# The 7x7 stage's normalisation, divided between ScalarE and VectorE

## The chip, the cores and the metric

The kernel runs on one core of one Trainium2 chip. The engines that matter here are TensorE (PE: the matrix products), VectorE (DVE), ScalarE (ACT) and SyncE (SP: it issues the transfers); GpSimd (POOL) only clears memory ahead of this stage. Each runs its own queue in order, and they meet at semaphores. The metric is the time of one execution in microseconds of device time; lower is better. It comes as a median of runs, beside one execution taken with the hardware profiler.

## The reference, cut to what matters

Four layers follow one another on x of 8 x 64 x 256 x 256 values in fp32; each normalises x in groups of two channels, applies a mixer, and adds the result to x. The change lies in the third:

```python
def _L2_conv_ref(x, kernel):
    kflip = jnp.flip(kernel, axis=(0, 1))
    w = jnp.tile(kflip[None, None], (c, 1, 1, 1))
    y = lax.conv_general_dilated(x, w, window_strides=(1, 1), padding='SAME', feature_group_count=c, ...)
    return y * jnp.tanh(jax.nn.softplus(y))
...
x = x + _L2_conv_ref(_gn(x), L2_conv_kernel)
```

So: normalise, convolve each channel with one and the same 7x7 kernel, multiply the result y by tanh(log(1 + exp(y))), add to x. The statistics of the new x are gathered on the way for the next layer.

## The kernel before, in words

`depthwise_mish` does this stage. An image (8 of them) is cut into NT = 8 tiles of CT = 8 channels. The tile lies in two sets of 64 partitions (q = 0 and 1), each with four channels, as two pairs (d = 0 and 1). The rows of the picture lie along the partitions, 64 at a time with a halo: blocks v = 0 to 3 of 1024 values a partition, and a shorter fifth one, the tail, of 512. So a tile has NBL = 5 blocks and an image has 40; a block has the number `at` in its image. Below, "full block" is v < 4.

The convolution is 7 banded matrix products (one for each kernel column) for each quarter of the output. The pair d = 0 is multiplied from its own set's partitions. The pair d = 1 is normalised across: it is written to the other set's partitions of `padded`, so that the four quarters of TensorE have work at the same time. `padded` (two of them, a tile each) holds the normalised tile with three empty columns at either side of a row.

`normalise(b, t)` on ScalarE writes it all, in six instructions: two over 128 partitions for the pairs on their own partitions (line 1117: 2048 values a partition; line 1119: 256 of the tail), and four over 64 partitions for the pairs that go across (lines 1123 and 1125, once for each q). It waits until tile t is in memory and until the products of tile t - 2, which had the same buffer, are done.

Blocks are gated in batches of two, 20 to an image, numbered k. Two tiles take five batches, which then repeat; in the five, the tail of the first tile is in batch 2 and that of the second in batch 4, and a tile's first block is in batches 0 and 2. For batch k:
- ScalarE: if a tile t begins in the batch, normalise tile t + 1; then exp of each block's sums out of PSUM (line 1145), Ln over the whole batch (1147), Tanh over the whole batch (1149). Ln and Tanh have a table load each ahead of them.
- VectorE: `cap` (1222), a min on each block between exp and Ln; after Tanh the product of sums and gate (1230), which frees the block's PSUM bank; the caps of batch k + 1; then for each block of k the addition to x (1238) and the statistics (1242, 1244, 1249 to 1251).
- TensorE: there are four PSUM banks (`SLOTS_PS`), so block `at` waits for the product of block `at - 4`, and a tile's first block for `normalised`.

The orders are written out by hand. ScalarE's and SyncE's programs are written through `images`: the first image, a loop over the six middle ones, the last image. TensorE's and VectorE's are one loop over eight images. SyncE loads three tiles ahead.

Of the kernel before, what the change touches and what calls it, by code (L numbers as in the profile page):

```python
# [8 lines left out]
ALU = mybir.AluOpType  # L9
ACT = mybir.ActivationFunctionType  # L10


C, H, W = 64, 256, 256
P = 128
# [5 lines left out]
NT = C // CT  # L20
# [907 lines left out]
KR = KS // 2  # L928
# [25 lines left out]
def depthwise_mish(nc, x, y, consts, kernel_all, stats_dram, moments, B):  # L954
# [5 lines left out]
    NS = 4  # L960
    NV = 4
    NBL = NV + 1
    HB = 64
    HT = 32
    TAIL = H - HT
    TILES = 4
    SLOTS_PS = 4
    CAP = float(np.exp(20.0))
    with Stage(nc, "dw") as s:
        x_tile = [s.sbuf(f"x{i}", [P, NV, 4, W]) for i in range(NS)]  # L970
# [24 lines left out]
        may_load = s.sem("may_load")  # L995
        may_store = s.sem("may_store")
        may_normalise = s.sem("may_normalise")
        may_multiply = s.sem("may_multiply")
        may_gate = s.sem("may_gate")
        may_aggregate = s.sem("may_aggregate")  # L1000
# [106 lines left out]
        def _(act):  # L1107
# [3 lines left out]
            def normalise(b, t):  # L1111
                i, n = t % 2, t % NS
                act.wait_ge(x_loaded[n], b * (TRANSFERS * NT // NS) + TRANSFERS * (t // NS) + TRANSFERS)

                act.wait_ge(conv_done, (b * NT + t + 1) * (NBL * TILES))
                nc.scalar.sem_inc(may_normalise, 1)
                nc.scalar.activation(padded[i][:, :, 0:2, KR:KR + W], x_tile[n][:, :, 0:2, :], ACT.Identity,
                                     scale=norm[:, b, t, 0, 0:1], bias=norm[:, b, t, 0, 1:2])
                nc.scalar.activation(padded_tail[i][:, 0, KR:KR + W], x_tail[n][:, 0, :], ACT.Identity,
                                     scale=norm_tail[:, b, t, 0:1], bias=norm_tail[:, b, t, 1:2])  # L1120
                for q in range(2):
                    own, other = slice(HB * q, HB * q + HB), slice(HB - HB * q, P - HB * q)
                    nc.scalar.activation(padded[i][other, :, 2:4, KR:KR + W], x_tile[n][own, :, 2:4, :], ACT.Identity,
                                         scale=norm[own, b, t, 1, 0:1], bias=norm[own, b, t, 1, 1:2])
                    last = nc.scalar.activation(padded_tail[i][other, 1, KR:KR + W], x_tail[n][own, 1, :], ACT.Identity,
                                                scale=norm_tail[own, b, t, 0:1], bias=norm_tail[own, b, t, 1:2])
                last.then_inc(normalised, 1)

            normalise(0, 0)

# [23 lines left out]
        def _(pe):  # L1154
            nc.tensor.sem_inc(conv_done, 2 * NBL * TILES)
            pe.wait_ge(bands_ready, 1)
            with pe.Fori(0, B) as b:
                for t in range(NT):
                    i = t % 2
                    pe.wait_ge(normalised, b * NT + t + 1)  # L1160
                    for v in range(NBL):
                        at = t * NBL + v
                        pe.wait_ge(product_ready, b * (NT * NBL) + at + 1)
# [19 lines left out]
        def _(dve):  # L1183
# [37 lines left out]
                    dve.wait_ge(exp_ready, b * (NT * NBL) + 2 * k + i + 1)  # L1221
                    nc.vector.tensor_scalar(top, top, CAP, None, ALU.min).then_inc(cap_ready, 1)

            with dve.Fori(0, B) as b:
                cap(b, 0)
                for k in range(BATCHES):
                    dve.wait_ge(tanh_ready, b * BATCHES + k + 1)
                    for i, (t, v) in enumerate(blocks_of(k)):
                        top = gate_of(k, i, v)
# [4 lines left out]
                    for i, (t, v) in enumerate(blocks_of(k)):  # L1234
# [8 lines left out]
                        else:  # L1243
# [3 lines left out]
                            for d in range(2):  # L1247
                                g = t * 2 + d
                                nc.vector.bn_aggr(image_moments[:, 0, g, :], stats[:, d, 0:1, :])
                                nc.vector.bn_aggr(image_moments[:, 1, g, :], stats[:, d, 1:NV, :])  # L1250
                                last = nc.vector.bn_aggr(image_moments[:, 2, g, :], stats_tail[:, :, :])
                last.then_inc(aggregated, 1)
                dve.wait_ge(aggregated, b + 1)
                for part in range(HALO_PARTS):
                    nc.vector.tensor_copy(mo[:, part, b, :, :], image_moments[:, part, :, :])


def mish_constants():
# [741 lines left out]
```

## Time and profile before

| | us |
|---|---|
| median of 3 runs | 16447.11 |
| lowest, highest | 16445.22, 16448.65 |
| the profiled execution | 16435.79 |
| its span | 16433.2 |
| the 7x7 stage's matrix products in it, first to last | 3393 to 5260 |
| all TensorE busy | 14761.1 (90%) |
| all VectorE busy | 11756.3 (72%) |
| all ScalarE busy | 8705.5 (53%) |

The profiled execution was 11.3 us under the median, and its span is 2.6 us shorter than its time. In the trace a matrix product over 64 x 512 stands as two records, so a full block has 56 records and not 28. Matmuls are pipelined: the length of a row of them runs some 0.2 us past the point at which the next row begins, so the time that a block takes is read from start to start. "Idle before" is the idle time of that engine ahead of the row, with what ended it. The 7x7 stage is 11% of the time; the rest of the program isn't touched.

### The profile page before, as it was taken

What the parts mean: (1) busy time and instruction counts of PE and PEld (TensorE: products, weight loads), DVE (VectorE), ACT (ScalarE), POOL (GpSimd) and SP (SyncE); (2) the same over time, 40 slices, a digit from 0 to 9 for tenths busy, and PEclk for the clock granted to TensorE, in tenths of its full rate; (3) what the DMA queues carried; (4) which work ended last, traced back from release to release, by engine and by line L of the source; (5) the groups of instructions that cost most, each with busy time, mean ns of one, the idle gap of its engine ahead of it and who ended that gap; (6) DMA issues with size and microseconds to landing.
All of it is one profiled execution on the core that took longest, in us unless ns stands there. A gap on an engine that the chain in (4) does not pass through costs nothing.

```text
span 16433.2 us, 765019 instructions
## 1 busy us (share of the span) xinstructions
PE 14761.1 (90%) x346258; PEld 9084.1 (55%) x346258; DVE 11756.3 (72%) x12554; ACT 8705.5 (53%) x10416; POOL 143.8 (1%) x155
## 2 busy tenths in 40 slices
PE   9889799989997899998998898999989899899988
PEld 9855455534443555555555555555555555555555
DVE  5578455556666677777777777777777777777777
ACT  1111111169997555555565555555555555555555
POOL 0011000000000000000000000000000000000000
PEclk9899899999998999999999999999999999999999
DMA  6599677767775111111111111111111111111111
GB/s 209 182 314 364 156 173 175 171 134 157 155 154 128 30 42 41 39 42 38 41 39 42 38 42 38 42 38 42 38 42 39 41 38 42 40 41 42 38 42 36
DMA packets 1566913, 1457.12 MB, mean 89 GB/s; under 512 B 639076, under 2 KB 1509044, under 8 KB 1553588
## 3 DMA queue, kind: packets, MB, share of 16 engines
q1 hardware_dynamic: 1528628, 1269.99, 32.0%
q0 software_dynamic: 35072, 138.42, 2.4%
q8 instruction: 2733, 44.78, 1.1%
q14 instruction: 480, 3.93, 0.1%
HBM read 867.04 MB, written 541.08 MB: 86 GB/s over the span
## 4 chain that ended last, share of the span: by engine, by line
PE 50%; ACT 8%; issue 8%; DVE 2%; ACTq 0%; DMA 0%; DVEq 0%; SPq 0%
PE l_ps_conv L1553 30%; PE l_ps_x L1540 9%; ACT l_grid L1715 5%; PE l_ps_y L1530 3%; PE l_ps_conv L1564 3%; PE l_ps_conv L1570 2%; PE l_ps_x L1511 2%; ACT l_spectrum L1696 1%; ACT l_gated L1745 1%; DVE l_x_res L1862 1%; DVE l_acc L1846 1%; PE l_ps_x L1530 1%; DVE l_wide L1827 0%; PE l_ps_y L1540 0%; PE l_ps_x L1522 0%
## 5 line engine op out<-in xcount | busy, mean ns | idle before, releaser
L1846 DVE SCALAR_TENSOR_TENSOR l_acc<-l_grid,l_w_dw,l_acc 128x1024 f32<-128x1024 f32 x4096 | 5231.2, 1282 | 91.7
L1553 PE MATMUL l_ps_conv<-l_grid,l_diag 32*32 32x512 f32 x147456 | 5070.7, 599 | 124.6 <-issue 66.1
L1553 PEld LDWEIGHTS l_ps_conv<-l_grid,l_diag 32*32 32x32 f32 x147456 | 2990.3, 103 | 2037.1 <-issue 998.6
L1827 DVE TENSOR_TENSOR l_wide<-l_wide,l_gain 128x1536 f32<-128x1536 f32 x1024 | 1753.7, 1753 | 835.6 <-ACT l_wide L1706 817.0
L1540 PE MATMUL l_ps_x<-l_to_pixel,l_wide 64*64 64x64 f32 x81920 | 1602.0, 222 | 727.1 <-ACT l_grid L1715 498.6
L1540 PEld LDWEIGHTS l_ps_x<-l_to_pixel,l_wide 64*64 64x64 f32 x81920 | 1414.4, 135 | 1459.4 <-issue 1449.6
L1715 ACT ACTIVATE l_grid<-l_ps_x 128x512 f32<-128x512 f32 x2560 | 1518.1, 652 | 927.6 <-PE l_ps_x L1540 921.7
L1745 ACT ACTIVATE l_gated<-l_ps_conv 128x512 f32<-128x512 f32 x1024 | 556.0, 595 | 2326.7 <-PE l_ps_conv L1553 2242.7
L1172 PE MATMUL dw_ps<-dw_padded,dw_band 64*64 64x512 f32 x14336 | 1586.9, 594 | 130.4 <-DVE dw_gate L1230 60.1
L1530 PE MATMUL l_ps_y<-l_w_in,l_spectrum 64*128 64x384 f32 x7168 | 1631.8, 529 | 26.4 <-ACT l_grid L1715 12.8
L851 PE MATMUL dil_ps<-dil_normed,dil_taps 64*32 64x512 f32 (+1 forms) x25200 | 1535.6, 596 | 112.1 <-ACT dil_normed L824 96.9
L1706 ACT ACTIVATE l_wide<-l_ps_y 128x768 f32<-128x768 f32 x1792 | 1448.6, 808 | 20.7 <-PE l_ps_y L1530 18.7
L851 PEld LDWEIGHTS dil_ps<-dil_normed,dil_taps 64*32 64x32 f32 x25200 | 849.0, 106 | 798.5 <-issue 684.3
L1172 PEld LDWEIGHTS dw_ps<-dw_padded,dw_band 64*64 64x64 f32 x14336 | 637.8, 133 | 1040.1 <-issue 1036.4
L1836 DVE TENSOR_TENSOR l_gated<-l_gated,l_ps_conv 128x512 f32<-128x512 f32 x1024 | 657.7, 684 | 755.0 <-ACT l_gated L1745 751.8
L1862 DVE TENSOR_TENSOR l_x_res<-l_ps_conv,l_x_res 128x1024 f32<-128x1024 f32 x256 | 313.5, 1225 | 967.1 <-PE l_ps_conv L1570 967.1
L824 ACT ACTIVATE dil_normed<-dil_raw,dil_norm_of 128x1024 f32<-128x1024 f32 (+3 forms) x80 | 265.2, 3373 | 1323.0 <-DMA dil_raw<-x 1019.5
L897 DVE SCALAR_TENSOR_TENSOR dil_raw<-dil_ps,dil_bias,dil_raw 128x512 f32<-128x512 f32 x560 | 420.4, 751 | 745.5 <-PE dil_ps L851 745.5
L1530 PEld LDWEIGHTS l_ps_y<-l_w_in,l_spectrum 64*128 64x128 f32 x7168 | 569.8, 186 | 234.0 <-issue 89.3
L1756 ACT ACTIVATE l_acc<-l_grid,l_zero,l_w_dw 128x1024 f32<-128x1024 f32 x512 | 634.7, 1240 | 36.0 <-DVE l_product L1854 6.8
L1770 ACT ACTIVATE l_product<-l_acc 64x1024 f32<-64x1024 f32 x256 | 270.4, 1056 | 723.3 <-DVE l_acc L1846 723.3
L1854 DVE TENSOR_TENSOR l_product<-l_product,l_acc 64x1024 f32<-64x1024 f32 x512 | 622.5, 1216 | 20.7
(134 smaller groups left out, 13902.5 us busy)
## 6 DMA issues: line engine op xcount, KB each, us to landing
fwd_x<-in_x SPq DMA_DIRECT2D x128, 1024.0 KB, 7.6
inv_x<-in_x SPq DMA_DIRECT2D x128, 1024.0 KB, 13.8
x<-inv_x POOLq DMA_DIRECT2D x128, 1024.0 KB, 9.2
dw_x<-x SPq DMA_DIRECT2D x512, 256.0 KB, 5.1
l_x_in<-x SPq DMA_DIRECT2D x512, 256.0 KB, 5.0
l_x_res<-x SPq DMA_DIRECT2D x512, 256.0 KB
out_y<-l_x_res SPq DMA_DIRECT2D x512, 256.0 KB, 3.6
x<-dw_x SPq DMA_DIRECT2D x384, 224.0 KB
```

What stands on the lines that cost most here:

```text
L851: last = nc.tensor.matmul(ps[m % NPS][32 * j:32 * j + 32, f0 - c0:f1 - c0, :], taps[64 * h:64 * h + 64, g, kw, 32 * j:32 * j + 32], normed ...
L1172: last = nc.tensor.matmul(bank[out:out + HB, d, :, :], band[rows, kw, :], padded[i][rows, v, 2 * d:2 * d + 2, kw:kw + W], start=(kw == 0), ...
L1530: nc.tensor.matmul(ps[:, f, 0:CIN], spectrum[f * C:(f + 1) * C, k, j, :, :].rearrange("p a b -> p (a b)"), w_in_s[f * C:(f + 1) * C, :], s ...
L1540: last = nc.tensor.matmul(ps[h * C:(h + 1) * C, p, at:at + PX], wide[k][p * PX:(p + 1) * PX, f, j, ct * P + h * C:ct * P + (h + 1) * C], t ...
L1553: last = nc.tensor.matmul(ps_conv[jp, g, :, :], diag[gp, ct, t, :], grid[i][gp, ct, 2 * j + kh:2 * j + kh + 2, kw:kw + W], start=(t == 0), ...
L1706: nc.scalar.activation(wide[k][:, :, j, :], ps[:, :, 0:CIN], ACT.Copy).then_inc(wide_ready, 1)
L1715: last = nc.scalar.activation(patches(i, k, ct, p), ps[:, p, :].rearrange("p (j r c) -> p j r c", r=PATCH, c=PATCH), ACT.Copy)
L1745: nc.scalar.activation(gated[i % 2][ct][:, a, :, :], ps_conv[:, a, :, :], ACT.Gelu).then_inc(gelu_ready, 1)
L1756: nc.scalar.activation(acc[h][:, :, :], grid[i][:, PTS, h * HR + kh:h * HR + kh + HR, kw:kw + W], ACT.Identity, scale=w_dw_s[:, PTS, TAPS ...
L1827: last = nc.vector.tensor_tensor(wide[k][:, f, :, :], wide[k][:, f, :, :], gain[:, :].unsqueeze(1).broadcast_to([P, NJ, CIN]), ALU.mult)
L1836: last = nc.vector.tensor_tensor(here, here, ps_conv[:, 2 + a, :, :], ALU.mult)
L1846: nc.vector.scalar_tensor_tensor(acc[h][:, :, :], grid[i][:, PTS, h * HR + kh:h * HR + kh + HR, kw:kw + W], w_dw_s[:, PTS, t:t + 1], acc[h ...
```

## The change

On ScalarE `normalise` keeps its first two instructions and signals `normalised` after them. The four that go across are now on VectorE, in a new function `cross(b, t)`, as multiply-and-add with the same two values for each partition, and signal `crossed`; TensorE waits for both at a tile's first block. VectorE reaches `cross` for tile t + 1 ahead of its wait for the Tanh of the batch in which tile t begins, so behind the additions and statistics of the batch before. `cross` waits for the tile's transfer and for tile t - 2's products, as `normalise` does. VectorE's loop over the images is now written through `images` (first, six in a loop, last), since the tile after an image's last is the next image's first.

```diff
@@ -995,6 +995,8 @@
         may_load = s.sem("may_load")
         may_store = s.sem("may_store")
         may_normalise = s.sem("may_normalise")
+        may_cross = s.sem("may_cross")
+        crossed = s.sem("crossed")
         may_multiply = s.sem("may_multiply")
         may_gate = s.sem("may_gate")
         may_aggregate = s.sem("may_aggregate")
@@ -1117,14 +1119,8 @@
                 nc.scalar.activation(padded[i][:, :, 0:2, KR:KR + W], x_tile[n][:, :, 0:2, :], ACT.Identity,
                                      scale=norm[:, b, t, 0, 0:1], bias=norm[:, b, t, 0, 1:2])
                 nc.scalar.activation(padded_tail[i][:, 0, KR:KR + W], x_tail[n][:, 0, :], ACT.Identity,
-                                     scale=norm_tail[:, b, t, 0:1], bias=norm_tail[:, b, t, 1:2])
-                for q in range(2):
-                    own, other = slice(HB * q, HB * q + HB), slice(HB - HB * q, P - HB * q)
-                    nc.scalar.activation(padded[i][other, :, 2:4, KR:KR + W], x_tile[n][own, :, 2:4, :], ACT.Identity,
-                                         scale=norm[own, b, t, 1, 0:1], bias=norm[own, b, t, 1, 1:2])
-                    last = nc.scalar.activation(padded_tail[i][other, 1, KR:KR + W], x_tail[n][own, 1, :], ACT.Identity,
-                                                scale=norm_tail[own, b, t, 0:1], bias=norm_tail[own, b, t, 1:2])
-                last.then_inc(normalised, 1)
+                                     scale=norm_tail[:, b, t, 0:1], bias=norm_tail[:, b, t, 1:2]
+                                     ).then_inc(normalised, 1)
 
             normalise(0, 0)
 
@@ -1158,6 +1154,7 @@
                 for t in range(NT):
                     i = t % 2
                     pe.wait_ge(normalised, b * NT + t + 1)
+                    pe.wait_ge(crossed, b * NT + t + 1)
                     for v in range(NBL):
                         at = t * NBL + v
                         pe.wait_ge(product_ready, b * (NT * NBL) + at + 1)
@@ -1221,9 +1218,34 @@
                     dve.wait_ge(exp_ready, b * (NT * NBL) + 2 * k + i + 1)
                     nc.vector.tensor_scalar(top, top, CAP, None, ALU.min).then_inc(cap_ready, 1)
 
-            with dve.Fori(0, B) as b:
+            def cross(b, t):
+
+                i, n = t % 2, t % NS
+                dve.wait_ge(x_loaded[n], b * (TRANSFERS * NT // NS) + TRANSFERS * (t // NS) + TRANSFERS)
+
+                dve.wait_ge(conv_done, (b * NT + t + 1) * (NBL * TILES))
+                nc.vector.sem_inc(may_cross, 1)
+                for q in range(2):
+                    own, other = slice(HB * q, HB * q + HB), slice(HB - HB * q, P - HB * q)
+                    nc.vector.tensor_scalar(padded[i][other, :, 2:4, KR:KR + W], x_tile[n][own, :, 2:4, :],
+                                            norm[own, b, t, 1, 0:1], norm[own, b, t, 1, 1:2], ALU.mult, ALU.add)
+                    last = nc.vector.tensor_scalar(padded_tail[i][other, 1, KR:KR + W], x_tail[n][own, 1, :],
+                                                   norm_tail[own, b, t, 0:1], norm_tail[own, b, t, 1:2], ALU.mult, ALU.add)
+                last.then_inc(crossed, 1)
+
+            dve.wait_ge(cleared, 2)
+
+            def image(b, first, last):
+                if first:
+                    cross(0, 0)
                 cap(b, 0)
                 for k in range(BATCHES):
+                    for i, (t, v) in enumerate(blocks_of(k)):
+                        if v == 0:
+                            if t < NT - 1:
+                                cross(b, t + 1)
+                            elif not last:
+                                cross(b + 1, 0)
                     dve.wait_ge(tanh_ready, b * BATCHES + k + 1)
                     for i, (t, v) in enumerate(blocks_of(k)):
                         top = gate_of(k, i, v)
@@ -1248,11 +1270,13 @@
                                 g = t * 2 + d
                                 nc.vector.bn_aggr(image_moments[:, 0, g, :], stats[:, d, 0:1, :])
                                 nc.vector.bn_aggr(image_moments[:, 1, g, :], stats[:, d, 1:NV, :])
-                                last = nc.vector.bn_aggr(image_moments[:, 2, g, :], stats_tail[:, :, :])
-                last.then_inc(aggregated, 1)
+                                summary = nc.vector.bn_aggr(image_moments[:, 2, g, :], stats_tail[:, :, :])
+                summary.then_inc(aggregated, 1)
                 dve.wait_ge(aggregated, b + 1)
                 for part in range(HALO_PARTS):
                     nc.vector.tensor_copy(mo[:, part, b, :, :], image_moments[:, part, :, :])
+
+            images(dve, image)
 
 
 def mish_constants():
```

VectorE's queue at the second batch-with-a-first-block of a pair of tiles (batch 2: the first tile's tail, the second tile's first block). Ahead of it are the additions of batch 1, behind it the products of batch 2. Before, in this stretch:

```order
L1238 TENSOR_TENSOR dw_x<-dw_x,dw_gate 128x1024
L1242 BN_STATS dw_stats<-dw_x 128x6 x2
L1227 REGISTER_ALU
L1230 TENSOR_TENSOR dw_gate<-dw_ps,dw_gate 128x512
L1230 TENSOR_TENSOR dw_gate<-dw_ps,dw_gate 128x1024
```

Of the change:

```order
L1260 TENSOR_TENSOR dw_x<-dw_x,dw_gate 128x1024
L1264 BN_STATS dw_stats<-dw_x 128x6 x2
L1230 TENSOR_SCALAR dw_padded<-dw_x,dw_norm 64x4x2x256
L1232 TENSOR_SCALAR dw_padded_tail<-dw_x_tail,dw_norm_tail 64x256
L1230 TENSOR_SCALAR dw_padded<-dw_x,dw_norm 64x4x2x256
L1232 TENSOR_SCALAR dw_padded_tail<-dw_x_tail,dw_norm_tail 64x256
L1252 TENSOR_TENSOR dw_gate<-dw_ps,dw_gate 128x512
L1252 TENSOR_TENSOR dw_gate<-dw_ps,dw_gate 128x1024
```

Four instructions now stand between the last addition of batch 1 and the first product of batch 2. At batch 0 it is the same.

ScalarE's queue at the same batch, from the Tanh of batch 1 to the first Ln of batch 2. Before:

```order
L1149 ACTIVATE dw_gate<-dw_gate 128x2048
L1117 ACTIVATE dw_padded<-dw_x,dw_norm 128x4x2x256
L1119 ACTIVATE dw_padded_tail<-dw_x_tail,dw_norm_tail 128x256
L1123 ACTIVATE dw_padded<-dw_x,dw_norm 64x4x2x256
L1125 ACTIVATE dw_padded_tail<-dw_x_tail,dw_norm_tail 64x256
L1123 ACTIVATE dw_padded<-dw_x,dw_norm 64x4x2x256
L1125 ACTIVATE dw_padded_tail<-dw_x_tail,dw_norm_tail 64x256
L1145 ACTIVATE dw_gate<-dw_ps 128x512
L1145 ACTIVATE dw_gate<-dw_ps 128x1024
```

Of the change:

```order
L1145 ACTIVATE dw_gate<-dw_gate 128x2048
L1119 ACTIVATE dw_padded<-dw_x,dw_norm 128x4x2x256
L1121 ACTIVATE dw_padded_tail<-dw_x_tail,dw_norm_tail 128x256
L1141 ACTIVATE dw_gate<-dw_ps 128x512
L1141 ACTIVATE dw_gate<-dw_ps 128x1024
```

The four across are gone from between Tanh and the next exps.

## Rows read from the trace of the kernel before

**Rows 1.** the stage's window: length, PE, PEld, DVE, ACT, POOL busy, clock, DMA, GB/s

```profile
3393.00:5260.00 1867.00, 1768.70 (x17920) 799.53 (x17920) 1263.64 (x1926) 1721.76 (x1338) 0.00 (x0) 0.99 0.70 151
```

**Rows 2.** waits in 3366:5290: total us, times, longest

```profile
DVE dw_gate L1222 <- ACT dw_gate L1145: 439.9, 136, 19.8
...
PE dw_ps L1172 <- DVE dw_gate L1230: 60.1, 40, 1.9
...
PE dw_ps L1172 <- issue: 31.5, 14, 4.4
...
DVE dw_gate L1222 <- issue: 15.2, 3, 5.8
```

**Rows 3.** timeline of PE: start, length, what, count, idle before

```profile
4388.41 24.28 PE L1172 MATMUL dw_ps<-dw_padded,dw_band 64*64 64x512 f32 x224
4412.47 3.24 PE L1176 MATMUL dw_ps<-dw_padded_tail,dw_band_tail 64*64 64x256 f32 x56
4415.49 18.60 PE L1172 MATMUL dw_ps<-dw_padded,dw_band 64*64 64x512 f32 x168
4435.94 6.25 PE L1172 MATMUL dw_ps<-dw_padded,dw_band 64*64 64x512 f32 x56 [1.85 <-DVE dw_gate L1230]
...
4445.01 24.27 PE L1172 MATMUL dw_ps<-dw_padded,dw_band 64*64 64x512 f32 x224
```

**Rows 4.** timeline of ACT, the same two tiles and the next

```profile
4420.33 2.09 ACT L1117 ACTIVATE dw_padded<-dw_x,dw_norm 128x2048 f32<-128x2048 f32 x1
...
4422.92 2.10 ACT L1123 ACTIVATE dw_padded<-dw_x,dw_norm 64x2048 f32<-64x2048 f32 x1
...
4428.00 1.48 ACT L1145 ACTIVATE dw_gate<-dw_ps 128x512 f32<-128x512 f32 x2
...
4433.59 1.48 ACT L1149 ACTIVATE dw_gate<-dw_gate 128x1536 f32<-128x1536 f32 x1
...
4469.55 1.02 ACT L1145 ACTIVATE dw_gate<-dw_ps 128x1024 f32<-128x1024 f32 x1 [1.03 <-PE dw_ps L1172]
...
4475.11 1.91 ACT L1149 ACTIVATE dw_gate<-dw_gate 128x2048 f32<-128x2048 f32 x1
4476.93 2.09 ACT L1117 ACTIVATE dw_padded<-dw_x,dw_norm 128x2048 f32<-128x2048 f32 x1
```

**Rows 5.** timeline of DVE, the same stretch

```profile
4429.52 0.69 DVE L1222 TENSOR_SCALAR dw_gate<-dw_gate 128x1024 f32<-128x1024 f32 x1 [0.48 <-ACT dw_gate L1145]
4430.12 1.22 DVE L1238 TENSOR_TENSOR dw_x<-dw_x,dw_gate 128x1024 f32<-128x1024 f32 x1
...
4435.11 1.82 DVE L1230 TENSOR_TENSOR dw_gate<-dw_ps,dw_gate 128x512 f32<-128x512 f32 x2
...
4461.81 1.22 DVE L1238 TENSOR_TENSOR dw_x<-dw_x,dw_gate 128x1024 f32<-128x1024 f32 x1
...
4466.25 0.13 DVE L1251 BATCH_NORM_AGGREGATE dw_image_moments<-dw_stats_tail 128x2 f32<-128x6 f32 x1
4467.64 2.36 DVE L1230 TENSOR_TENSOR dw_gate<-dw_ps,dw_gate 128x1024 f32<-128x1024 f32 x2 [1.26 <-ACT dw_gate L1149]
```

**Rows 6.** DVE groups by line and shape: busy, mean ns, idle before

```profile
L1222 DVE TENSOR_SCALAR dw_gate<-dw_gate 128x1024 f32<-128x1024 f32 x256 | 173.7, 689 | 275.9 <-ACT dw_gate L1145 260.3 <-issue 15.2
...
L1222 DVE TENSOR_SCALAR dw_gate<-dw_gate 128x512 f32<-128x512 f32 x64 | 27.1, 423 | 179.6 <-ACT dw_gate L1145 179.6
...
L1816 DVE TENSOR_SCALAR l_diag<-l_ident,l_w_dw 128x32 f32<-128x32 f32 x18 | 2.7, 232 | 31.3 <-DMA l_w_in<-in_w_in 31.3
...
L154 DVE TENSOR_SCALAR norm_root<-norm_root 128x32 f32<-128x32 f32 x1 | 0.2, 181 | 0.0
```

**Rows 7.** timeline of DVE, where the stage begins

```profile
3374.88 0.20 DVE L1196 COPY dw_norm<-dw_norm_all 64x128 f32<-64x128 f32 x1
...
3386.32 0.62 DVE L1212 TENSOR_TENSOR dw_band_tail<-dw_band,dw_same_block 128x448 f32<-128x448 f32 x1
```

**Rows 8.** timeline of PE, where the stage begins

```profile
3393.19 7.00 PE L1172 MATMUL dw_ps<-dw_padded,dw_band 64*64 64x512 f32 x44 [36.69 <-ACT dw_padded_tail L1125]
```

## The prediction

> **What bounds the kernel now.** I read the windows first. In the 7x7 stage TensorE is busy 1768.7 of 1867 us, ScalarE 1721.8 and VectorE 1263.6 [rows 1]. TensorE is the bound, with ScalarE close behind it; VectorE has a third of its time free. The stage can give back only what TensorE idles. Then the waits: TensorE idles 60.1 us in 40 waits for VectorE's product (the one that frees a PSUM bank), none over 1.9 us, and 31.5 us in 14 waits named "issue" [rows 2]. The latter are two at each of the seven returns of TensorE's loop over the images, and nothing in the change touches them.
>
> The timeline shows the pattern [rows 3]. Four full blocks take 4412.47 - 4388.41 = 24.06 us, so a block 6.015; the tail takes 3.02. Two tiles are worth 8 x 6.015 + 2 x 3.02 = 54.16 us of products and take 4445.01 - 4388.41 = 56.60: 2.44 us too much. It lies between 4415.49 and 4435.94, where three blocks should take 18.05 and take 20.45. The reader should see that the idle time shown, 1.85, is less than the loss of 2.40, since the ends of matmuls run over.
>
> Where do the 2.40 come from? I call t0 the end of batch 1's products, the start of the first tail (4412.47; one pair later 4445.01 + 24.06 = 4469.07).
> - Batch 1: exp begins 0.48 behind t0 (4469.55), its Tanh ends at 4475.11 + 1.91 = 4477.02, t0 + 7.95 [rows 4]. A product begins 0.04 later, takes 1.22, and TensorE starts 0.14 behind it: t0 + 9.35. The block that waits could start at t0 + 3.02 + 6.015 = 9.04. Loss 0.3.
> - Batch 2: normalising begins at t0 + 7.86 (4476.93); from its start to the next exp it takes 4428.00 - 4420.33 = 7.67, and from there to Tanh's end 4433.59 + 1.48 - 4428.00 = 7.07 [rows 4]. The product begins 0.04 later and TensorE 0.83 behind that (4435.11 to 4435.94) [rows 3, 5]: t0 + 23.47. The block could start at t0 + 3.02 + 3 x 6.015 + 0.3 = 21.37. Loss 2.1.
>
> Together 2.4, as measured. So the second loss hangs on ScalarE's 7.67 us of normalising ahead of the exps, and there are 32 such pairs.
>
> **The change: what ScalarE gives up.** The four instructions across go. The two that stay take 4422.92 - 4420.33 = 2.59, and the next starts 0.09 before that [rows 4]: 2.5 in place of 7.67. ScalarE is then 5.2 us earlier in batch 2, Tanh ends at t0 + 7.86 + 2.5 + 7.07 = 17.43, and the product could free the bank long before it is wanted. ScalarE is out of the way.
>
> **What VectorE takes on.** The trace has no such instruction, so I price it by the nearest. A min over 1024 fp32 values, memory to memory, takes 0.689 us, over 512 0.423 [rows 6]: 0.52 ns a value, so 1.22 us for 2048 and 0.29 for 256. These have their number in the instruction. One that reads it for each partition, over 32 values, takes 0.232 against 0.181 [rows 6]: 0.05 more. That makes 1.27 and 0.34, twice each: 3.23 us. For five starts (four instructions, one wait) I add 0.04 each, the gap between a Tanh and its product: X = 3.4 us a tile. ScalarE took 5.2 for the same. The two bounds: the instructions reach into each other as other neighbours do (the next starts 0.60 behind a 0.69 cap, rows 5), 0.09 less for each of five, X = 3.0; and the slow rate below, X = 5.8. I take 3.4, because the operation and the memory are those of the 0.689 row, and because a copy over 64 partitions with gaps in its source and target, 128 values, took 0.20 [rows 7]: at the slow rate below it would be 0.28. The target's gap after each 256 values should then not cost the fast rate.
>
> Does X lie on the path? `cross` stands between the additions of the batch before and the first product.
> - Batch 2, afterwards: exps begin at t0 + 7.86 + 2.5 = 10.36 and last 1.48; the second cap begins 0.04 later and the addition 0.60 after it (4429.52 to 4430.12): 12.48. Additions and statistics of batch 1 take 4435.11 - 4430.12 = 4.99: 17.47 [rows 4, 5]. Then X, then 0.83 until TensorE starts: t0 + 18.30 + X, wanted at 21.37. So there are 3.07 us for X without a loss, and X = 3.4 loses 0.35.
> - Batch 0: with t1 its end of products, exps end at 0.48 + 1.02, cap and all 2.14; the additions of batch 4 (one full, one tail) take 4466.38 - 4461.81 = 4.57: 6.71. Then X, and 1.36 for a full product and its start; wanted at two blocks, 12.03. There are 3.96 us for X: no loss.
>
> So each pair loses 0.3 + 0.35 in place of 0.3 + 2.1: 1.75 us saved, times 32 = 56. Each 0.1 us of X beyond 3.07 costs 3.2 us in all. The transfers are the same and `cross` never waits for its tile t - 2, whose products were done before the cap ahead of it.
>
> At the start both engines now work side by side. VectorE is done with the bands at 3386.94 [rows 7], ends `cross` at 3390.3, and TensorE starts 0.24 behind, at 3390.6 where it was 3393.19 [rows 8]: 2.6 saved. Sum: 56 + 2.6 = 59 us. On the profiled execution's 16435.8 that makes 16377; the median of the runs is 11.3 above it, 16388.
>
> The Trainium skill has a rule that speaks against the lower bound of X: VectorE: DVE Perf Modes, section "Two Vector instructions with no wait between them", says that an instruction whose input or output starts in another group of 32 partitions than the last one's is held until all before it have finished. By it none of `cross` can overlap its neighbours, X stays at 3.4, and the sum at 59; without it X could be 3.0 and the sum 70. No row here has two such instructions in a row.
>
> **Rival 1: the wait moves to VectorE, and the kernel is slower.** VectorE at the slow rate: products of 1024 values out of PSUM come two in 2.36 us, and one of 1024 with one of 512 in 1.82 [rows 5]: 1.05 ns a value. 2048 values would take 2.35 with the 0.05, 256 0.46, X = 5.8. Batch 0 then loses 5.8 - 3.96 = 1.84. It makes the products late that stand ahead of the caps of batch 1, so Ln starts 1.4 later, and batch 2 loses about 2.5. A pair loses 4.35 in place of 2.40: 1.95 x 32 = 62 us slower, 16509. The kernel is slower from X of about 4.7 on. For it: the gaps in the rows of `padded`, and reading one half of the partitions while writing the other, which no row shows. Against it: the 0.20 us copy and the 0.689 us min.
> The Trainium skill, same page, section "Mode 2×_2P — use both read ports for one tensor", gives the fast rate to one-source fp32 instructions in SBUF whose outermost dimension is even; it is 4 here. By that rule this rival falls.
>
> **Rival 2: a part of the gain.** X between 3.9 and 4.6: starts that cost more than 0.04, or traffic between the halves. At 4.2 batch 2 loses 1.13 and batch 0 0.24: 0.73 x 32 + 2.6 = 26 us faster, 16421.
>
> **Rival 3: given back where the images meet.** VectorE has three waits named "issue" ahead of a cap, up to 5.8 us long [rows 2], where its loop returns. They are covered now, since TensorE idles there too and the cap waits for ScalarE anyway. With three copies of the image in VectorE's program and `cross` ahead of the product, such a gap could come to lie on the path: seven times 5.8 is 41 at most, 18 us faster remain, 16429.
>
> **Rival 4: it doesn't do what it says.** In the order of VectorE's queue the four stand where the text says, ahead of the product, and ScalarE's are gone. I give this nothing.
>
> **Chances.** Forecast 0.75, with X from 3.0 to 3.9: at 3.07 and below all 2.1 are saved, 70 us, 16377; at 3.9 40 us, 16407. Rival 1 0.09, rival 2 0.10, rival 3 0.06. The range starts at 16366, the 70 us and 11 more for the 31.5 us at the images' edges, which can turn out a third smaller. It ends at 16425, taking in most of rival 2 and leaving rival 1 out. A measurement of this kernel can tell some 0.2%, 33 us, from no change. Faster by more than that: the forecast and the better part of rival 2, 0.78; within: 0.12; slower: 0.10.
>
> **What would show it.** `cross` over 2048 values at some 1.3 us, where 2.3 would mean rival 1. TensorE's wait for the product once every two tiles down from 1.85 to some 0.3 us, a pair of tiles at 54.8; a second one at the tails only if X is over 4. ScalarE busy some 340 us less in the stage (64 x 5.3), VectorE some 205 more. ScalarE's idle time should now be for TensorE's products. I am wrong if VectorE's products start late because of `cross`, or if TensorE's waits go and the time does not.

## The result, and the profile after

| | before | changed |
|---|---|---|
| median, of 5 runs each | 16448.65 | 16373.67 |
| lowest, highest | 16445.22, 16471.04 | 16339.95, 16383.54 |
| the profiled execution, its span | 16435.79, 16433.2 | 16345.47, 16343.8 |
| first product of the 7x7 stage to the start of its last tail | 1859.2 | 1803.0 |
| from there to the end (the fourth layer) | 11180.9 | 11150.7 |

The ratio of the times, estimated from runs taken in turn, is 0.9945, 95% interval 0.993 to 0.9959: 90 us faster, where 59 were forecast. The interval reaches from 67 to 115 us, and the two medians stand 75 us apart. On the forecast's base the ratio gives 16357, 9 us below the range's lower end; the miss is small, and the interval reaches back into the range, but e12 below gives the same ratio again (0.9943). The last two lines of the table tell where the surprise lies: the 7x7 stage gave what it was to give, and some 30 us more came out of a layer whose code the change doesn't touch.

First the stage. The window over it, then its waits, in the columns of [rows 1] and [rows 2]:

```profile
3390.00:5201.00 1811.00, 1770.07 (x17920) 826.13 (x17920) 1473.67 (x2178) 1403.07 (x1086) 0.00 (x0) 0.99 0.72 156
```

```profile
ACT dw_gate L1141 <- PE dw_ps L1169: 357.1, 103, 6.3
...
PE dw_ps L1169 <- issue: 30.5, 11, 3.9
...
DVE dw_gate L1219 <- issue: 22.1, 4, 6.2
```

ScalarE is busy 1403.1 us where it was 1721.8 [rows 1], 319 less where some 340 were forecast; VectorE 1473.7 where it was 1263.6, 210 more where 205 were. TensorE's 60.1 us in 40 waits for the product [rows 2] have no line of their own any more. ScalarE now waits 357.1 us in 103 waits for TensorE's products: it is no longer late. Of the two lines "issue", TensorE's is as it was (31.5 before), VectorE's is 7 us longer (15.2 before).

TensorE's timeline over two tiles, as [rows 3]:

```profile
3446.33 24.29 PE L1169 MATMUL dw_ps<-dw_padded,dw_band 64*64 64x512 f32 x224
3470.39 3.25 PE L1173 MATMUL dw_ps<-dw_padded_tail,dw_band_tail 64*64 64x256 f32 x56
3473.41 24.87 PE L1169 MATMUL dw_ps<-dw_padded,dw_band 64*64 64x512 f32 x224
3498.08 3.23 PE L1173 MATMUL dw_ps<-dw_padded_tail,dw_band_tail 64*64 64x256 f32 x56
3501.10 24.29 PE L1169 MATMUL dw_ps<-dw_padded,dw_band 64*64 64x512 f32 x224
```

From 3446.33 to 3501.10 are 54.77 us, where 56.60 stood and 54.8 was forecast. The four blocks of the first tile take 24.06, those of the second 24.67: the 0.61 are what is left of 2.40. No idle time is printed, since the ends of matmuls run over such gaps. In later images a pair takes 54.86.

VectorE's timeline at a batch 2 of the changed kernel, as [rows 5], from `cross` to the products:

```profile
4165.64 1.34 DVE L1230 TENSOR_SCALAR dw_padded<-dw_x,dw_norm 64x2048 f32<-64x2048 f32 x1
4166.90 0.40 DVE L1232 TENSOR_SCALAR dw_padded_tail<-dw_x_tail,dw_norm_tail 64x256 f32<-64x256 f32 x1
4167.32 1.35 DVE L1230 TENSOR_SCALAR dw_padded<-dw_x,dw_norm 64x2048 f32<-64x2048 f32 x1
4168.58 0.42 DVE L1232 TENSOR_SCALAR dw_padded_tail<-dw_x_tail,dw_norm_tail 64x256 f32<-64x256 f32 x1
4169.03 1.82 DVE L1252 TENSOR_TENSOR dw_gate<-dw_ps,dw_gate 128x512 f32<-128x512 f32 x2
```

`cross` goes from 4165.64 to 4169.03, X = 3.39 us: 3.4 had been put together from three other instructions. The product begins 0.03 behind it, and Tanh had ended before (ScalarE's timeline of the same batch, as [rows 4]):

```profile
4156.03 2.09 ACT L1119 ACTIVATE dw_padded<-dw_x,dw_norm 128x2048 f32<-128x2048 f32 x1
...
4158.51 1.48 ACT L1141 ACTIVATE dw_gate<-dw_ps 128x512 f32<-128x512 f32 x2
...
4164.10 1.48 ACT L1145 ACTIVATE dw_gate<-dw_gate 128x1536 f32<-128x1536 f32 x1
```

ScalarE's own normalising takes 4158.51 - 4156.03 = 2.48 us (forecast 2.5), and Tanh ends at 4165.58, 3.4 us before the product begins. The product now hangs on VectorE's own queue, as the prediction had it for this batch.

The rows of `cross` also show what the Trainium skill says in VectorE: DVE Perf Modes, section "Two Vector instructions with no wait between them". An instruction that starts in the same partitions as the one ahead (the two tails, 4166.90 and 4168.58) begins 0.08 and 0.09 us before the other's end; one that changes them (4167.32, and the product at 4169.03) begins 0.02 or 0.03 behind it. The trace agrees; it is a matter of 0.1 us for each change. The prediction had taken more from the rule, that none of `cross` can overlap its neighbours: the two tails start where the instruction ahead of them does, aren't held, and do overlap.

The stage's start and end. The first product of the changed kernel, then the last tail of each (before, after):

```profile
3390.05 10.27 PE L1169 MATMUL dw_ps<-dw_padded,dw_band 64*64 64x512 f32 x80 [34.50 <-DVE dw_padded_tail L1232]
```

```profile
5252.35 3.23 PE L1176 MATMUL dw_ps<-dw_padded_tail,dw_band_tail 64*64 64x256 f32 x56
```

```profile
5193.06 3.23 PE L1173 MATMUL dw_ps<-dw_padded_tail,dw_band_tail 64*64 64x256 f32 x56
```

The first product comes 3.1 us earlier than in [rows 8] (2.6 forecast) and is now released by VectorE. The last tail starts 59.3 us earlier: the forecast's 59, to a third of a microsecond.

Now the rest. TensorE's waits named "issue" in the fourth layer, before and after (total us, times, longest):

```profile
PE l_ps_x L1540 <- issue: 96.0, 205, 1.7
PE l_ps_conv L1553 <- issue: 66.1, 44, 6.1
...
PE l_ps_conv L1564 <- issue: 34.5, 58, 1.3
```

```profile
PE l_ps_x L1564 <- issue: 81.4, 191, 1.2
PE l_ps_conv L1577 <- issue: 54.2, 30, 3.2
...
PE l_ps_conv L1588 <- issue: 17.9, 41, 1.0
```

96.0, 66.1 and 34.5 have become 81.4, 54.2 and 17.9: 43 us less, in waits for which the profile names no engine. These lines aren't on the stage that was changed.

### The profile page after: what moved, and what is told of

Same layout as the page of the kernel before. It is cut to its first block, busy times and chain, and to the rows that moved or that the text cites. A ratio compares the mean times of both kernels' runs of the same rounds, so it can differ in the third digit from the quotient of the medians.

```text
span 16343.8 us, 765076 instructions
## 1 busy us (share of the span) xinstructions
PE 14771.2 (90%) x346258; PEld 9105.0 (56%) x346258; DVE 11967.8 (73%) x12810; ACT 8380.5 (51%) x10160; POOL 143.5 (1%) x155
## 4 chain that ended last, share of the span: by engine, by line
PE 50%; ACT 8%; issue 7%; DVE 2%; ACTq 0%; DMA 0%; DVEq 0%; SPq 0%
PE l_ps_conv L1577 30%; PE l_ps_x L1564 9%; ACT l_grid L1739 5%; PE l_ps_y L1554 3%; PE l_ps_conv L1588 3%; PE l_ps_conv L1594 2%; PE l_ps_x L1535 2%; ACT l_spectrum L1720 1%; ACT l_gated L1769 1%; DVE l_x_res L1886 1%; DVE l_acc L1870 1%; PE l_ps_x L1554 1%; DVE l_wide L1851 0%; PE l_ps_x L1546 0%; PE l_ps_y L1564 0%
## 5 line engine op out<-in xcount | busy, mean ns | idle before, releaser
L1577 PE MATMUL l_ps_conv<-l_grid,l_diag 32*32 32x512 f32 x147456 | 5083.3, 599 | 110.0 <-issue 54.2
L1169 PE MATMUL dw_ps<-dw_padded,dw_band 64*64 64x512 f32 x14336 | 1589.3, 594 | 69.9 <-DVE dw_padded_tail L1232 34.5
```

What stands on the lines that cost most here:

```text
L1169: last = nc.tensor.matmul(bank[out:out + HB, d, :, :], band[rows, kw, :], padded[i][rows, v, 2 * d:2 * d + 2, kw:kw + W], start=(kw == 0), ...
L1577: last = nc.tensor.matmul(ps_conv[jp, g, :, :], diag[gp, ct, t, :], grid[i][gp, ct, 2 * j + kh:2 * j + kh + 2, kw:kw + W], start=(t == 0), ...
```

## The experiments

Each kernel is compared with the kernel before in runs taken in turn with its own, in one of three groups of runs, each on one chip. That one's median was 16485, 16520 and 16434 us in the three groups, so only ratios and the stages' patterns are compared across them. "Rest" is the span less the start of the last tail.

| kernel | ratio (95%) | two tiles | stage | rest |
|---|---|---|---|---|
| first group | | | | |
| e1, VectorE's loops only | 0.9996 (0.9987 to 1.0005) | 56.60 | 1851.9 | 11235.5 |
| e2, cross in pieces | 0.9965 (0.9953 to 0.9977) | 56.04 | 1837.6 | 11203.3 |
| e3, half of the move | 0.9963 (0.9949 to 0.9977) | 55.89 | 1826.1 | 11199.5 |
| e4, cross behind the products | 0.9947 (0.9934 to 0.9961) | 55.12 | 1806.2 | 11169.8 |
| second group | | | | |
| e5, second wait only | 0.9981 (0.9972 to 0.9990) | 56.61 | 1850.9 | 11231.9 |
| e6, the change with one wait | 0.9959 (0.9945 to 0.9973) | 54.86 | 1802.7 | 11271.2 |
| e7, cross where there is room | 0.9938 (0.9924 to 0.9952) | 54.86 | 1797.4 | 11226.7 |
| e8, before again | 1.0000 (0.9991 to 1.0009) | 56.60 | 1851.6 | 11283.2 |
| third group | | | | |
| e9, 8 more instructions | 0.9983 (0.9974 to 0.9992) | 56.60 | 1851.3 | 11156.7 |
| e10, 4 more | 0.9982 (0.9973 to 0.9991) | 56.60 | 1851.3 | 11138.8 |
| e11, 16 more | 0.9985 (0.9976 to 0.9994) | 56.60 | 1851.1 | 11154.1 |
| e12, the change again | 0.9943 (0.9930 to 0.9957) | 54.86 | 1796.5 | 11153.2 |

"Two tiles" is the median over the images of the time from one pair's first product to the next's, from the trace; stage and rest are of the one profiled execution.

### The stage: what makes a pair of tiles long

**e2: the same relief for ScalarE, a longer cross.** Does ScalarE's relief alone make the gain?

```diff
-                    nc.vector.tensor_scalar(padded[i][other, :, 2:4, KR:KR + W], x_tile[n][own, :, 2:4, :],
-                                            norm[own, b, t, 1, 0:1], norm[own, b, t, 1, 1:2], ALU.mult, ALU.add)
+                    for v in range(NV):
+                        nc.vector.tensor_scalar(padded[i][other, v, 2:4, KR:KR + W], x_tile[n][own, v, 2:4, :],
+                                                norm[own, b, t, 1, 0:1], norm[own, b, t, 1, 1:2], ALU.mult, ALU.add)
```

> The changed kernel, with each 64x2048 instruction of cross cut into four of 64x512, so eight and two tails in place of two and two. ScalarE is relieved just as much; only X, VectorE's time ahead of the product, grows from the 3.39 us seen to some 4.8 (a 64x512 at 1.345 - 1536 x 0.52 ns = 0.55, some 0.48 from start to start). My theory (the path is last cap, additions, cross, product, with 3.07 us of room in batch 2 and 3.96 in batch 0): batch 2 loses 1.7, batch 0 0.8, a pair of tiles takes 56.5 to 56.9 us, as long as before; total some 55 us slower than the changed kernel. Rival (what counted was ScalarE's relief, VectorE has a third of its time free and hides this): 54.8 a pair, no change from the changed kernel.

VectorE's timeline at a batch 2, then TensorE's around it:

```profile
3715.24 1.91 DVE L1231 TENSOR_SCALAR dw_padded<-dw_x,dw_norm 64x512 f32<-64x512 f32 x4
...
3719.80 1.82 DVE L1253 TENSOR_TENSOR dw_gate<-dw_ps,dw_gate 128x512 f32<-128x512 f32 x2
```

```profile
3673.66 24.29 PE L1169 MATMUL dw_ps<-dw_padded,dw_band 64*64 64x512 f32 x224
3698.37 3.25 PE L1173 MATMUL dw_ps<-dw_padded_tail,dw_band_tail 64*64 64x256 f32 x56 [0.42 <-DVE dw_gate L1253]
3701.41 18.26 PE L1169 MATMUL dw_ps<-dw_padded,dw_band 64*64 64x512 f32 x168
3720.64 6.25 PE L1169 MATMUL dw_ps<-dw_padded,dw_band 64*64 64x512 f32 x56 [0.97 <-DVE dw_gate L1253]
...
3729.70 24.28 PE L1169 MATMUL dw_ps<-dw_padded,dw_band 64*64 64x512 f32 x224
```

X is 4.56 us (3715.24 to 3719.80), less than the 4.8 assumed. The tail starts at 3698.37, 0.65 later than four blocks of 6.015 would have it; by the forecast batch 0 loses X - 3.96 = 0.60. Block 3 of the second tile starts at 3720.64, 1.18 late. By the forecast's chain it starts at t0 + 18.30 + 4.56 = 22.86. It was wanted at t0 + 21.07, the tail and three blocks with nothing lost, plus the 0.65 by which the tail came late: 21.72. That gives 1.14. Batch 1's 0.3 isn't lost beside the 0.65, which the expectation had overlooked, as it had put X too high; so it came out at 56.5 to 56.9. Both of the forecast's chains hold to 0.05 us. The rival falls: ScalarE has the same relief and a pair takes 56.04 (3673.66 to 3729.70) in place of 54.86. It is still less than the 56.60 of the kernel before, and in all e2 is 0.0020, 33 us, over the changed kernel's ratio, where 55 were expected.

**e3: half of the move.**

```diff
+                own, other = slice(0, HB), slice(HB, P)
+                nc.scalar.activation(padded[i][other, :, 2:4, KR:KR + W], x_tile[n][own, :, 2:4, :], ACT.Identity, ...)
+                nc.scalar.activation(padded_tail[i][other, 1, KR:KR + W], x_tail[n][own, 1, :], ACT.Identity, ...)
...
-                for q in range(2):
+                for q in (1,):
```

> Half of the move: the first set's pair across stays on ScalarE, the second set's goes to VectorE. X is 1.7 us, ScalarE's normalising 5.1 in place of 2.5. My theory: exps of batch 2 start at t0 + 12.96, last 1.48, cap and additions take 0.64 + 4.99, cross 1.7, product and start 0.83: t0 + 22.60, wanted at 21.37, so 1.2 us lost in batch 2, a pair takes 55.7 us; total some 28 us slower than the changed kernel and 30 faster than before. Rival (the loss is in proportion to VectorE's work ahead of the product, less of it is better): 54.5 a pair, some 10 us faster than the changed kernel.

```profile
3712.62 18.60 PE L1174 MATMUL dw_ps<-dw_padded,dw_band 64*64 64x512 f32 x168
3732.36 6.25 PE L1174 MATMUL dw_ps<-dw_padded,dw_band 64*64 64x512 f32 x56 [1.14 <-DVE dw_gate L1257]
```

In TensorE's timeline block 3 starts at 3732.36, 1.69 behind three blocks: 0.3 and 1.4, where 0.3 and 1.2 were expected. A pair takes 55.89 (55.7 expected). So less work ahead of the product, with more on ScalarE, is worse: the exps come later, and the additions stand behind the caps behind the exps. The two engines' works lie in one chain there, and one is not simply traded for the other. Against the kernel before it is 0.9963, of which the second wait has its share (below).

**e4: cross behind the products.** Can the last 0.35 be had?

```diff
-                    for i, (t, v) in enumerate(blocks_of(k)):
-                        if v == 0: ... cross(...)
                     dve.wait_ge(tanh_ready, b * BATCHES + k + 1)
                     ... the batch's products
+                    for i, (t, v) in enumerate(blocks_of(k)):
+                        if v == 0: ... cross(...)
                     if k < BATCHES - 1:
                         cap(b, k + 1)
```

> The changed kernel, with cross placed behind the batch's two products and ahead of the next batch's caps, in place of ahead of the wait for Tanh. VectorE idles there for the next exps, so cross should cost nothing on the path of either batch. My theory: the loss of 0.35 in batch 2 goes, a pair takes 54.16 + 0.3 = 54.46 us, total some 10 us faster than the changed kernel. Rival (cross now holds up the caps, and with them Ln and Tanh of the next batch): products of batch 0 end 9.9 us behind its end, cross at 13.3, the second exp of batch 1 at 13.5, so 0.2 us of room; with 0.5 us less it would cost 0.3 us a pair and the time is as the changed kernel's.

```profile
3708.54 18.28 PE L1169 MATMUL dw_ps<-dw_padded,dw_band 64*64 64x512 f32 x168 [0.37 <-DVE dw_gate L1246]
3726.61 3.23 PE L1173 MATMUL dw_ps<-dw_padded_tail,dw_band_tail 64*64 64x256 f32 x56
3729.96 2.38 PE L1169 MATMUL dw_ps<-dw_padded,dw_band 64*64 64x512 f32 x20
```

```profile
3702.00 1.92 ACT L1143 ACTIVATE dw_gate<-dw_gate 128x2048 f32<-128x2048 f32 x1 [0.27 <-DVE dw_gate L1219]
```

TensorE waits for a product once more, 0.37 us at 3708.54, and starts a tile 0.33 late at 3729.96. ScalarE's timeline (the same batch 1) shows an Ln that waited 0.27 us for a cap. In the stage Ln waits so 35 times, 29 of them 0.3 us and the longest 1.81 where an image begins; in the changed kernel it does 3 times. My theory fell and the rival stood: behind the products of batch 0, `cross` holds up the caps of batch 1. A pair takes 55.12, 0.26 more than in the changed kernel; the ratios, 0.9947 and 0.9945, can't be told apart.

**e7: ahead of the products in batch 0, behind them in batch 2.**

```diff
+                    across(0)
                     dve.wait_ge(tanh_ready, b * BATCHES + k + 1)
                     ... the batch's products
+                    across(1)
                     if k < BATCHES - 1:
                         cap(b, k + 1)
```

(`across(place)` calls `cross` if the first block of a tile is the batch's block number `place`.)

> The changed kernel with cross where each batch has room: in batch 0 ahead of the products as in the changed kernel (3.39 of 3.96 us), in batch 2 behind the products and ahead of the caps of batch 3, where VectorE waited 1.2 and 3.1 us for the exps. My theory: neither is on the path, a pair takes 54.16 + 0.3 = 54.46 us, 10 us faster than the changed kernel. Rival (behind the products of batch 2 it delays the caps, as it did in batch 0 in the run with all of it behind the products): 54.8 or more.

```profile
3680.68 24.30 PE L1169 MATMUL dw_ps<-dw_padded,dw_band 64*64 64x512 f32 x224
3704.76 3.23 PE L1173 MATMUL dw_ps<-dw_padded_tail,dw_band_tail 64*64 64x256 f32 x56
3707.79 24.62 PE L1169 MATMUL dw_ps<-dw_padded,dw_band 64*64 64x512 f32 x224
3732.20 3.23 PE L1173 MATMUL dw_ps<-dw_padded_tail,dw_band_tail 64*64 64x256 f32 x56
3735.54 4.96 PE L1169 MATMUL dw_ps<-dw_padded,dw_band 64*64 64x512 f32 x44
```

```profile
3734.17 2.36 DVE L1255 TENSOR_TENSOR dw_gate<-dw_ps,dw_gate 128x1024 f32<-128x1024 f32 x2 [0.94 <-ACT dw_gate L1145]
```

A pair takes 54.86, from 3680.68 to 3735.54: no gain again, though not for the rival's reason. The second tile's four blocks take 24.41 (24.67 in the changed kernel), so batch 2's loss is gone. But the next tile starts 3.34 behind its tail's start in place of 3.02. VectorE's row says why: the first product of batch 3 begins at 3734.17, takes 1.22, and TensorE starts 0.15 later. That is the 0.3 of the forecast's batch 1 once more. Batches 1 and 3 are both followed by a tail and a block, 9.04 us, and the chain from exp to product takes 9.35. In the changed kernel the second one is hidden behind batch 2's 0.31. By this working, with this chain as it is, a pair takes 54.16 + 0.31 + 0.31 = 54.8 at the least, wherever `cross` stands; no run took the chain apart. By its ratio, 0.9938, this is the lowest of all the kernels, but the intervals overlap with the changed kernel's 0.9945 and 0.9943, and the trace gives no reason for a difference.

### The rest: 30 us in the fourth layer

**e1: is it VectorE's longer program?** The kernel before, with VectorE's program as first image, loop, last image.

```diff
-            with dve.Fori(0, B) as b:
+            def image(b, first, last):
                 cap(b, 0)
...
+            images(dve, image)
```

> The kernel before, with VectorE's program written as first image, loop over six, last image, and nothing else of the change: no cross, no second wait. It tells whether the 30 us that the changed kernel lost outside the 7x7 stage (its fourth layer's part, 11181 us before, 11151 after) come with the length or place of the code. Theory A (code: more rows for VectorE ahead of the fourth layer shift the fetches of its code): the 7x7 stage keeps 56.6 us a pair of tiles and some 1862 us, the fourth layer's part is some 30 us shorter, 16418. Theory B (the fourth layer's part differs from run to run by tens of us, whatever the code): the time lies within 10 us of the kernel before's of the same session, and its fourth layer's part anywhere from 11150 to 11190.

Ratio 0.9996. Theory A falls. Its rest, 11235.5, stands 32 to 66 us over that of the three others of its group, which all have TensorE's second wait; each rest is one execution's.

**e5 and e6: is it TensorE's second wait?** e5 is the kernel before with that wait and nothing else; e6 is the change without it. In e6 VectorE waits for ScalarE's part and TensorE for VectorE's alone.

```diff
 e5:
-                                     scale=norm_tail[:, b, t, 0:1], bias=norm_tail[:, b, t, 1:2])
+                                     scale=norm_tail[:, b, t, 0:1], bias=norm_tail[:, b, t, 1:2]).then_inc(crossed, 1)
...
                     pe.wait_ge(normalised, b * NT + t + 1)
+                    pe.wait_ge(crossed, b * NT + t + 1)
 e6:
-                    pe.wait_ge(normalised, b * NT + t + 1)
                     pe.wait_ge(crossed, b * NT + t + 1)
...
+                    if q == 1:
+                        dve.wait_ge(normalised, b * NT + t + 1)
                     last = nc.vector.tensor_scalar(padded_tail[i][other, 1, KR:KR + W], ...)
```

> The kernel before, with TensorE's second wait at each tile's first block and nothing else of the change: ScalarE signals crossed after its second instruction, long before normalised, so the wait is never the one that lasts. TensorE's program is 8 instructions longer ahead of the fourth layer. Theory C (the 30 us outside the 7x7 stage come with the place of TensorE's code for the fourth layer, which these 8 instructions shift): the 7x7 stage keeps 56.6 us a pair of tiles, the fourth layer's part is some 30 us shorter than in the kernel before on the same chip, ratio some 0.998. Theory D (they come with the work moved between the engines, or by chance): the time and the fourth layer's part are the kernel before's, ratio 1.000.

> The changed kernel with one wait on TensorE as before: VectorE waits for normalised ahead of the last instruction of cross (ScalarE's part ends some 7 us earlier there, so this wait is not felt), and TensorE waits for crossed alone. TensorE's program is as long as the kernel before's. Theory C: a pair of tiles takes 54.8 us as in the changed kernel, the fourth layer's part is the kernel before's, in all some 57 us faster than before, ratio 0.9965. Theory D: as fast as the changed kernel, ratio 0.9945.

> The kernel before, unchanged, profiled on the same chip as the three others of this call, to tell how far its stages differ from execution to execution and from chip to chip. Theory C: its fourth layer's part is within 15 us of the one-wait kernel's and some 30 us longer than that of the kernels with the second wait. Theory D: no such order. Either: 56.6 us a pair of tiles.

TensorE's "issue" waits in the fourth layer, of e8 (before again), e5 and e6:

```profile
PE l_ps_x L1540 <- issue: 141.1, 270, 1.7
...
PE l_ps_conv L1564 <- issue: 42.7, 63, 1.3
```

```profile
PE l_ps_x L1542 <- issue: 116.6, 236, 1.5
...
PE l_ps_conv L1566 <- issue: 26.4, 51, 0.8
```

```profile
PE l_ps_x L1565 <- issue: 135.3, 268, 1.7
...
PE l_ps_conv L1589 <- issue: 41.8, 64, 1.3
```

The wait alone is worth 0.9981, with a pair of tiles at 56.61 as before: 32 us by the medians, none of them in the two tiles' pattern. The change without it is worth 0.9959 where 0.9965 was expected, 62 us by the medians, and its rest (11271.2) and its "issue" waits (135.3 and 41.8) stand with e8's (11283.2; 141.1 and 42.7), not with e5's (11231.9; 116.6 and 26.4). So the two halves of the surprise were taken apart: 0.9981 x 0.9959 = 0.9940, and the changed kernel has 0.9945.

**e9, e10, e11: the wait, or the place of the code?** The wait adds 8 instructions to TensorE's program ahead of the fourth layer. Here other instructions are added behind the 7x7 stage, executed once:

```diff
             pe.wait_ge(setup_ready, SETUPS)
+            for _ in range(8):          # 4 in e10, 16 in e11
+                nc.tensor.sem_inc(may_start, 1)
```

> The kernel before, with 8 increments of a semaphore that nobody waits for in TensorE's program of the fourth layer, executed once, ahead of its loops. The 7x7 stage is untouched. Theory C (the place of the fourth layer's code in TensorE's program decides how long its fetches take; 8 instructions more ahead of it are worth 30 us): fourth layer's part some 30 us shorter than the kernel before's, ratio 0.998, as with the second wait alone (0.9981). Rival D (the second wait itself does something to the 7x7 stage's end or to TensorE's state, the place is nothing): ratio 1.000.

> As the kernel with 8 increments, with 4. Theory C says that the ratio moves, without saying which way: if it is the place within a fetched piece, 4 instructions can do as much as 8, half, nothing, or the reverse. Rival D: 1.000.

> As the kernel with 8 increments, with 16. If what counts is a steady shift, 16 give more than 8 (0.996 or so); if the place repeats with a fetched piece, anything from 0.996 to 1.002. Rival D: 1.000.

> The changed kernel again, on the same chip as the three others of this call. A pair of tiles takes 54.8 us; its ratio to the kernel before is 0.9945 as before. Theory C: that is 0.9981 from TensorE's 8 instructions more, times 0.9964 from the 7x7 stage (59 us), so its ratio stands 0.0036 under that of the kernel with 8 increments.

0.9983, 0.9982 and 0.9985: instructions that do nothing, in a layer that nobody changed, make the kernel 25 to 30 us faster by the ratios, each clear of 1, and the three can't be told from each other. Their rest (11138.8 to 11156.7) is that of the changed kernel on the same chip (11153.2); of the kernel before no trace was taken in this group. So the gain comes with instructions put into TensorE's program ahead of the fourth layer's loops, whatever they are, and it does not grow with their number: the kernel before has its code in a poor place. Instructions put elsewhere in TensorE's program were not tried, so the place of the layer's code and the length of the program aren't told apart. The changed kernel again gave 0.9943, 0.0040 under e9 (0.0036 expected).

What these waits are for can be read from the traces. The profile lists transfers named "instruction" on queue q8, of 16 KiB each: in the fourth layer, from 5300 us on, 2346 in the kernel before and 2343 in the changed one, of 1.09 and 1.10 us on average. TensorE has 355 waits named "issue" of over 0.15 us there before and 305 after. Of them 334 and 287, 94%, end 1.2 to 2.2 us behind the end of such a transfer, where a moment picked at random does in 21% of cases. So most of them are waits for program code. The transfers are as many as before; fewer of them are waited for. It is the same within a group: 432 waits in e8 and 434 in e6, 382 in e5 and 389 in e7; 402 in e1, 344 to 363 in e2 to e4. The longest one at the layer's taps (line 1553 of the kernel before) is 6.0 to 6.5 us in the four traces whose TensorE program is as long as before (before, e1, e6, e8), and 3.1 to 3.3 us in the ten others.

What makes a place poor isn't settled. The Trainium skill, Runtime: NRT & Kernel Launch, section "Instruction fetch mechanics", says that a taken branch to code outside what the engine holds has to fetch it first. That would fit with waits that end behind instruction transfers, but no run here shows which branch it is or how much is held, and with 4, 8 and 16 alike there is no rule for a good place.

## Why the prediction was wrong

- **What bounds the kernel**: right. TensorE, with a wait once in two tiles that hangs on ScalarE's normalising.
- **The first loss of 0.3, at batch 1**: right, and there still. Batch 3 has the same one. The forecast didn't count it, since batch 2's loss covers it in both kernels; it decides what can be won beyond the change (e7).
- **What ScalarE gives up**: 2.5 us of its own, measured 2.48.
- **X**: 3.4, measured 3.39. Such closeness is in part luck: its parts were each a little off and made up for it. The 2048 values take 1.35 where 1.27 was put together, the 256 take 0.41 where it was 0.34, and two of the five starts overlap by 0.08 where 0.04 had been added. The fast rate held, so rival 1 (1.05 ns a value, slower by 62 us) did not come. e2 shows that its mechanism is real: with X at 4.56 a pair takes 56.04, 1.2 us more than at 3.39.
- **The rooms of 3.07 and 3.96 us for X**: the chains behind them are right to 0.05 by e2. The 3.07 holds as long as batch 0 loses nothing; where it does, batch 1's 0.3 is covered.
- **The stage**: 59 us forecast, 59.3 measured, the start's 2.6 being 3.1.
- **Rival 3 (given back where the images meet)**: VectorE's "issue" waits ahead of caps went from 15.2 to 22.1 us, and TensorE's at the loop's returns from 31.5 to 30.5; nothing was given back that can be seen.
- **The step that failed** is the sum's last: "Sum: 56 + 2.6 = 59 us. On the profiled execution's 16435.8 that makes 16377". It takes the time outside the stage as fixed, at nothing, because its code isn't touched. The mechanism in the stage was right; this term was missing. The change also put 8 instructions into TensorE's program, and by e5, e9, e10 and e11 such an addition is worth 25 to 31 us, in TensorE's waits for instruction transfers in the fourth layer. The range's 11 us for "issue" waits looked at the image edges of the stage alone [rows 2], where nothing changed; the larger ones of the fourth layer (197 us in the three groups shown above) stood on no row of the forecast.

## What to carry to other kernels

Work a wait out as two chains from the same event, one for each engine, and ask of each how much room it has: that gave the stage's gain to a microsecond, with some luck in X, where the engines' busy shares alone don't say what the move is worth. Work that goes to a freer engine costs what its place in that engine's queue costs; look for the waits behind it before looking at the share of busy time. And before a difference of a few tenths of a per cent is put down to an edit, add a few idle instructions to the old kernel: here they were worth a third of it, and could be had without the change. Waits named "issue" that end soon behind a transfer named "instruction" are the sign of it.

## What the runs showed of the hardware that was not expected

- TensorE's time in a looped layer depends on where its code stands in the program: 4, 8 or 16 more instructions, executed once ahead of the loops, gave 0.9982, 0.9983 and 0.9985 of the kernel before. The waits that shrank are named "issue" (141.1 and 42.7 us in e8, 116.6 and 26.4 in e5), and over all the traces 94% of those in the layer end 1.2 to 2.2 us behind a 16 KiB transfer of instructions.
- A VectorE multiply-and-add that reads 64 partitions and writes the other 64, with three empty columns at each side of the target's rows, took 1.346 us for 2048 fp32 values and 0.412 for 256, where ScalarE took 2.10 and 0.58 for the same. Cut into pieces of 512 values it took 0.549 each.
- The same kernel's median was 16434 to 16520 us in the three groups of runs of the table, so a difference of 90 us is read from kernels that ran in turn, not from two tables. The average transfer of instructions in the fourth layer took 1.09, 1.11 and 1.13 us in these groups, in the order of the medians 16434, 16485 and 16520; that the one makes the other is not shown.
